# Keys from centred rows, the first banks rebuilt, and every second mask of layer 0 on VectorE

**Profile.** How to read it: one execution, slowest core, us unless ns; L and a number is a source line. 1 busy time by engine, 2 the same in 40 slices (tenths; PEclk the granted TensorE clock), 3 DMA queues, 4 the chain that set the end, 5 groups by cost and what they waited for, 6 DMA issues and landing times.

```text
span 361.3 us, 9792 instructions
## 1 busy us (share of the span) xinstructions
PE 339.6 (94%) x4062; PEld 298.6 (83%) x4062; DVE 277.0 (77%) x663; ACT 229.9 (64%) x290; POOL 90.2 (25%) x116
## 2 busy tenths in 40 slices
PE   8399999999988999999999999999999999999991
PEld 5289999944435677779999999999999999899991
DVE  2988999898988899995553232357979979979995
ACT  4999799399998899880000000026989849899630
POOL 8425392622233000000000000122103523203432
PEclk9859999999999999999999999999999999999997
DMA  8999920000000000000000000000000000000001
GB/s 143 106 149 107 107 23 2 3 1 2 0 1 2 2 3 0 2 2 2 4 3 2 2 4 2 2 2 4 0 2 3 2 3 2 0 2 3 2 29 31
DMA packets 5835, 6.81 MB, mean 19 GB/s; under 512 B 416, under 2 KB 5280, under 8 KB 5792
## 3 DMA queue, kind: packets, MB, share of 16 engines
q0 software_dynamic: 4352, 4.20, 12.5%
q1 hardware_dynamic: 1296, 1.73, 1.4%
q10 hardware_dynamic: 144, 0.26, 0.2%
HBM read 18.24 MB, written 0.52 MB: 52 GB/s over the span
## 4 chain that ended last, share of the span: by engine, by line
PE 56%; DVE 17%; ACT 15%; issue 7%; POOL 3%; POOLq 0%; ACTq 0%; DVEq 0%
PE psum L1872 22%; PE psum L1648 14%; ACT prob L571 8%; PE psum L1848 8%; ACT prob L677 4%; PE psum L1881 4%; PE psum L1880 3%; DVE prob L1112 2%; DVE prob L980 2%; DVE prob L1130 2%; DVE y L1165 1%; DVE prob L1121 1%; DVE stats L883 1%; POOL rstd L421 1%; PE psum L1521 1%
## 5 line engine op out<-in xcount | busy, mean ns | idle before, releaser
L1648 PE MATMUL psum<-prob 128*128 128x195 bf16 x1536 | 142.6, 252 | 7.0 <-DVE prob L462 6.0
L1648 PEld LDWEIGHTS psum<-prob 128*128 128x128 fp8e4 x1536 | 136.7, 97 | 9.1 <-issue 6.5
L571 ACT ACTIVATE prob<-r_row,sd 128x1024 int8<-128x1024 f32 x96 | 101.6, 1136 | 0.2
L1872 PE MATMUL psum<-val,prob 128*128 128x128 f16 x1536 | 87.3, 218 | 0.0
L1872 PEld LDWEIGHTS psum<-val,prob 128*128 128x128 f16 x1536 | 86.6, 97 | 0.1
L523 ACT ACTIVATE xT<-psum 128x256 f32<-128x256 f32 x12 | 4.5, 378 | 80.4 <-PE psum L1550 80.4
L1880 PE MATMUL psum<-adj,hide 128*128 128x512 fp8e4 x128 | 48.5, 379 | 1.5 <-ACT xT L689 0.6
L1881 PE MATMUL psum<-r_row 72*128 72x512 bf16 (+1 forms) x128 | 48.6, 380 | 0.0
L419 POOL TENSOR_SCALAR v<-mv 128x4 f32<-128x4 f32 (+1 forms) x13 | 5.4, 419 | 159.4 <-DVE mv L890 159.4
L941 DVE TENSOR_REDUCE e<-psum 128x256 f32<-128x512 f32 x12 | 8.3, 691 | 43.6 <-PE psum L1872 43.6
L1112 DVE TENSOR_TENSOR prob<-prob,adj 128x512 int32<-128x512 int32 x48 | 34.3, 721 | 5.0 <-ACT prob L571 4.7
(11 more groups left out here) (124 smaller groups left out, 369.9 us busy)
## 6 DMA issues: line engine op xcount, KB each, us to landing
adj<-adj_t POOLq DMA_DIRECT2D x16, 256.0 KB, 22.2
x<-x_rows SPq DMA_DIRECT2D x1, 512.0 KB, 6.8
out_rows<-x SPq DMA_DIRECT2D x3, 128.0 KB, 1.8
wts<-weights SPq DMA_DIRECT2D x1, 278.0 KB, 3.8
xT<-x_turned ACTq DMA_DIRECT2D x1, 256.0 KB, 3.3
xT<-x_turned SPq DMA_DIRECT2D x1, 256.0 KB, 3.5
wts<-weights SPq DMA_DIRECT2D x1, 131.0 KB, 3.1
out_rows<-x SPq DMA_DIRECT2D x2, 64.0 KB, 1.7
```

The lines of the kernel that those rows point to most:

```text
L571: act.activation(signs[:, gs, jt, :], r_row[:, gs, :], ACT.Sign, bias=sd[:, al, jt, 1:2]).then_inc(signs_ready, 1)
L1648: last = pe.matmul(pair_sums(n)[:, t, m, :], mask[m][:, g, jt, i * PART:(i + 1) * PART], upper[al][:, jt, m].rearrange("p k f -> p (k f)") ...
L1872: last = pe.matmul(product_sums(k, q), prob16[:, g, jt, a, q * PART:(q + 1) * PART], val16[:, (n + 1) % 2, jt, 0:HALF], start=(q == 0 and ...
```

**Starting point.**

| what | value |
|---|---|
| median of 3 runs | 363.72 us (363.3 to 363.94) |
| the profiled execution's own time | 363.13 us |
| its span | 361.3 us |
| TensorE busy | 339.6 us (94%) |
| VectorE busy | 277.0 us (77%) |
| ScalarE busy | 229.9 us (64%) |
| GpSimd busy | 90.2 us (25%) |
| granted clock, 10 to 20 us and 20 to 30 us | 0.77 and 0.72 of full |
| ScalarE busy, 60 to 70 us | 4.58 of 10 us |

**Reference program.**

```python
def _L0_gnn_ref(inputs, adj, W, a):              # L2 and L3 have the same shape
    Wh = inputs @ W
    e = (Wh @ a_src)[:, None] + (Wh @ a_dst)[None, :]
    e = jnp.where(e > 0, e, ALPHA * e)
    attention = softmax(jnp.where(adj > 0, e, NEG_BIG), axis=1)
    return elu(attention @ Wh)

def _L1_gnn_ref(h, adj, w_k, w_q):
    h = h - h.mean(axis=-1, keepdims=True)
    h = h / jnp.maximum(norm(h, axis=-1, keepdims=True), EPS)
    k, q = h @ w_k, h @ w_q
    a_att = softmax(k @ q.T / sqrt(8), axis=-1)
    a = adj * a_att
    a = a / a.sum(axis=-1, keepdims=True)
    return (a + (a @ a) @ (a @ a) / 6 + (a @ a) / 2) @ h   # the four-term series, told in short

x = _layernorm(x + _L0_gnn_ref(x, adj, ...))
x = _layernorm(x + _L1_gnn_ref(x, adj, ...))
...
```

**Modification.**

- The key path turns and multiplies the centred rows as they are; the scale to unit length is applied afterwards by VectorE while it reads the keys out of PSUM (`scaled_keys_dve` in place of `keys_act`). The unit rows are still made, for the product.
- The first banks of PSUM are dealt out anew: row spreads use banks 0 and 1 in turn, the values banks 7, 4, 6, 5, and small sums move to bank 7.
- All 16 second masks of layer 0 are made by VectorE and none by GpSimd.
- The maxima of groups 2 and 3 are split by VectorE, those of 0 and 1 by GpSimd.
- The lists of TensorE, VectorE and ScalarE are reordered from the start to the end of the first product. Ahead of the first unit VectorE's list now has the first group's pieces, and masks 1 to 3 come after them; ScalarE spreads rows 2 and 3 ahead of signs 1 and on.

```diff
         def wh(al, g):
-            bank = (MISC, TR, SRC, 3)[g] if al == 0 else MISC
+            bank = (MISC, TR, WH, SRC)[g] if al == 0 else MISC
         def first_row_bank(g):
-            return psum[:, (WH, 0, 1, WH)[g], :]
+            return psum[:, g % 2, :]
-        SECOND_BY_DVE = [tuple(range(8)), ...]
+        SECOND_BY_DVE = [tuple(range(16)), ...]
+        MAX_BY_DVE = (2, 3)
+        FIRST_NORMS_BY_ACT = 0
...
             bounds_pool(pool)
-            masks_pool(pool, 0, 8, 12)
             length_norm_pool(pool, 0)
-            masks_pool(pool, 0, 12, 13)
             split_rows(pool, 0)
-            masks_pool(pool, 0, 13, 16)
...
-            max_parts_pool(pool, 0)
-            max_parts_pool(pool, 1)
-            max_parts_pool(pool, 2)
-            max_parts_pool(pool, 3)
+            max_parts(pool, 0, m_step)
+            max_parts(pool, 1, m_step)
...
-        def keys_act(act, g):
-            act.wait_ge(kq_done, g + 1)
-            if g > 0:
-                act.wait_ge(stacks_ready, g)
-            act.activation(kq[:, 0], keys_bank(), ACT.Copy).then_inc(kq_read, 1)
+        def scaled_keys_dve(dve, g):
+            b = norm_at(0, g) % 2
+            dve.wait_ge(kq_done, g + 1)
+            dve.wait_ge(length_ready, g + 1)
+            if g > 0:
+                dve.wait_ge(stacks_ready, g)
+            dve.scalar_tensor_tensor(out=kq[:, 0], in0=keys_bank(), scalar=float(F) ** -0.5,
+                                     in1=rstd[:, b, 1, :].unsqueeze(2).to_broadcast([PART, GT, 2 * E]),
+                                     op0=ALU.mult, op1=ALU.mult).then_inc(kq_read, 1)
...
         def turn_h_pe(pe, g):
+            b = norm_at(0, g) % 2
             if g > 0:
                 pe.wait_ge(kq_read, g)
-            else:
-                pe.wait_ge(wnorm_ready, 1)
-            turn_pe(pe, turn_at("h", g), y, g, hn_ready, g + 1)
+                pe.wait_ge(xT_ready, g)
+            pe.wait_ge(centered_ready, g + 1)
+            for q in range(GP):
+                two = h[:, b, 2 * q:2 * q + 2, :].rearrange("p t f -> p (t f)")
+                last = pe.transpose(turn_bank()[:, q * PART:(q + 1) * PART], two, ident[:, :])
+            last.then_inc(tr_done, 1)
...
             masks_dve(dve, 0, 0, 1)
+            values_in_pieces(dve, 0, 0, 0)
             second_dve(dve, 0, 0, 1)
-            values_in_pieces(dve, 0, 0, 0)
+            values_in_pieces(dve, 0, 0, 1)
             hide_dve(dve, 0)
-            values_in_pieces(dve, 0, 0, 1)
+            last_piece(dve, 0, 0)
             values_in_pieces(dve, 0, 1, 0)
             values_in_pieces(dve, 0, 2, 0)
             values_in_pieces(dve, 0, 3, 0)
+            values_in_pieces(dve, 0, 1, 1)
             masks_dve(dve, 0, 1, 3)
             second_dve(dve, 0, 1, 3)
-            last_piece(dve, 0, 0)
             masks_dve(dve, 0, 3, 4)
...
-            signs_act(act, 0, 1, 4)
             spread_act(act, 0, 2)
             spread_act(act, 0, 3)
-            signs_act(act, 0, 4, 13)
+            signs_act(act, 0, 1, 5)
+            hide_act(act, 1)
+            signs_act(act, 0, 5, 16)
...
-                        pe.wait_ge((row_ready, scaled_ready, scaled_ready)[p], (3, NG, NG - 1)[p])
+                        pe.wait_ge((row_ready, dmax_ready, scaled_ready)[p], (NG, 1, NG)[p])
...
-            stay_warm_pe(pe, 4)
-            unit_pe(pe, 0, (1,), 0)
             later_wa_pe(pe)
-            unit_pe(pe, 0, (2, 0), 0)
+            stay_warm_pe(pe, 7)
+            unit_pe(pe, 0, (0, 1, 2), 0)
+            unit_pe(pe, 0, (0, 2, 1), 1)
+            unit_pe(pe, 0, (0, 1, 2), 2)
+            unit_pe(pe, 0, (1, 2), 3)
+            unit_pe(pe, 0, (2,), 4)
             wnorm_pe(pe)
```

More of the change, by code:

```diff
@@ L330, in wait_second, with parts_before @@
             engine.wait_ge(second_ready if second_by_dve(al, u) else mask1_ready, seconds(al, u))
+        def parts_before(g):
+            return sum((m in MAX_BY_DVE) == (g in MAX_BY_DVE) for m in range(g))
         def hidden_by_act(u):
@@ L399, in keys @@
                 n += 1
+                engine.wait_ge(step, n)
                 if a < 2:
-                    engine.wait_ge(step, n)
                     engine.tensor_tensor(kq[:, a + 1], kq[:, a], kq_part[:, a], ALU.subtract).then_inc(step, 1)
                     n += 1
[L404 to L407, removed]
                 engine.tensor_copy(ks[:, :, a, :, :], kq_part[:, a, :, 0:E].unsqueeze(2).to_broadcast([PART, GT, 3, E]))
@@ L579, in normalize_act @@
             for q in range(GT):
-                last = act.activation(x[:, g * GT + q, :], y[:, g * GT + q, :], ACT.Copy, scale=rstd[:, b, 0, q:q + 1])
+                last = act.activation(x[:, g * GT + q, :], h[:, b, q, :] if layer == 0 else y[:, g * GT + q, :], ACT.Copy, scale=rstd[:, b, 0, q:q + 1])
             last.then_inc(x_act_ready, 1)
@@ L823, in _ @@
             turned_act(act, turn_at("h", 2), 2)
             stack_act(act, 1)
-            keys_act(act, 2)
-            for n in range(1, 4):
+            max_act(act, 1)
+            max_act(act, 2)
+            exp_act(act, 0, 3)
+            for n in range(3, 6):
                 max_act(act, n)
-            exp_act(act, 0, 3)
             stack_act(act, 2)
-            for n in range(4, 10):
+            for n in range(6, 10):
                 max_act(act, n)
             turned_act(act, turn_at("h", 3), 3)
-            max_act(act, 10)
@@ L834, in _ @@
-            max_act(act, 11)
-            keys_act(act, 3)
-            for n in range(12, 16):
+            for n in range(10, 16):
                 max_act(act, n)
             stack_act(act, 3)
-            for n in range(16, 27):
+            for n in range(16, 28):
                 max_act(act, n)
             turned_max_act(act, 0)
-            for n in range(27, 32):
-                max_act(act, n)
+            max_act(act, 28)
+            max_act(act, 29)
             turned_max_act(act, 1)
-            exp_pair_act(act, 0)
+            max_act(act, 30)
@@ L846, in _ @@
+            max_act(act, 31)
             turned_max_act(act, 2)
[L847 to L853, removed]
+            for n in range(0, 6, 2):
                 exp_pair_act(act, n)
@@ L856, in _ @@
                 part_pair_act(act, n + 1)
[L857 to L865, removed]
+            exp_pair_act(act, 6)
+            turned_max_act(act, 3)
+            exp_pair_act(act, 7)
+            exp_pair_act(act, 8)
+            part_pair_act(act, 7)
+            for n in range(9, 15, 2):
                 exp_pair_act(act, n)
@@ L868, in _ @@
                 exp_pair_act(act, n + 1)
+            for n in range(15, 31, 4):
+                exp_pair_act(act, n)
+                exp_pair_act(act, n + 1)
+                part_pair_act(act, n)
                 exp_pair_act(act, n + 2)
+                part_pair_act(act, n + 2)
                 exp_pair_act(act, n + 3)
-                part_pair_act(act, n + 2)
             exp_pair_act(act, 31)
@@ L1138, in rows_dve @@
             dve.wait_ge(pair_read, 2 * k + (2 if half is None else half + 1))
+            if al == 0 and g > 1:
+                dve.wait_ge(tr_done, g - 1)
+                if norm_by_act(g - 2):
+                    wait_x(dve, g - 2)
             dve.wait_ge(c0_ready, k + 1)
@@ L1456, in _ @@
             lower_max_dve(dve, 1)
-            max_dve(dve, 25)
             join_max_dve(dve, 2)
-            max_dve(dve, 26)
-            max_dve(dve, 27)
+            for n in range(25, 28):
+                max_dve(dve, n)
             turned_max_dve(dve, 2)
+            lower_max_dve(dve, 2)
             max_dve(dve, 28)
-            lower_max_dve(dve, 2)
+            max_parts(dve, 2, m_step_dve)
             for n in range(29, 32):
@@ L1469, in _ @@
             rest_pair_dve(dve, 0)
+            rest_pair_dve(dve, 1)
+            part_pair_dve(dve, 2)
             lower_max_dve(dve, 3)
-            part_pair_dve(dve, 2)
-            for n in range(1, 4):
+            rest_pair_dve(dve, 2)
+            max_parts(dve, 3, m_step_dve)
+            part_pair_dve(dve, 4)
+            for n in range(3, 6):
                 rest_pair_dve(dve, n)
-            for n in range(4, 8, 2):
-                part_pair_dve(dve, n)
+            part_pair_dve(dve, 6)
@@ L1476, in _ @@
+            rest_pair_dve(dve, 6)
+            part_pair_dve(dve, 8)
+            for n in range(7, 10):
                 rest_pair_dve(dve, n)
-                rest_pair_dve(dve, n + 1)
-            part_pair_dve(dve, 8)
-            rest_pair_dve(dve, 8)
+            part_pair_dve(dve, 10)
             product_sums_dve(dve, 0, 0)
-            rest_pair_dve(dve, 9)
-            part_pair_dve(dve, 10)
+            rest_pair_dve(dve, 10)
+            part_pair_dve(dve, 12)
             product_rows_dve(dve, 0, 0)
-            for n in range(10, 18, 4):
+            for n in range(11, 14):
@@ L1485, in _ @@
                 rest_pair_dve(dve, n)
-                part_pair_dve(dve, n + 2)
```

(143 more changed lines are left out.)

217 lines of the change are left out of this document (97 added, 120 removed).

**Effect.** The edit saved 0.72% of the run time.

| | before | after |
|---|---|---|
| median | 363.72 us (5 runs, 362.73 to 363.94) | 360.79 us (5 runs, 360.61 to 361.3) |
| ratio of the runs | 1 | 0.9928, 95% interval 0.9912 to 0.9944 |
| profiled execution: its time, its span | 363.13 us, 361.3 us | 360.61 us, 358.8 us |

The change makes the kernel faster, by 2.6 us as the ratio has it (0.0072 of 363.7 us). That is inside the range of the prediction and a little under half of the 5.4 us that its sum gave. From the page of the kernel after: span, busy time by engine, the granted clock in 40 slices, and the chain that ended last, by engine and by line.

A forecast was written before the change was run, and what follows sets the result against it. It took TensorE's first-layer matmuls, then the maxima on ScalarE and VectorE, as limits. 4.4 us from the start, less 1 us VectorE load, plus 2 us last split made 5.4 us: 358.3 us, range 353.5 to 362.8 us.

The forecast's parts named there:

- the 5.4 us that its sum gave: Whole kernel: 4.4 us from the start, less 1 us for VectorE's load, plus 2 us from the last split.
- TensorE should start near 14 us: Layer 0 start: VectorE finishes the first group's pieces ahead of masks 1 to 3, so TensorE starts earlier than 18.40 us.
- some nine steps instead of three: Layer 0 on TensorE: steps done by 24 us, six more than before, at 0.73 us each.
- About 4.4 us: Start of layer 0: six extra TensorE steps times 0.73 us, expected to arrive at the end of the kernel.
- signs and masks pace TensorE up to 24 us: Start of layer 0: after the early start, signs and masks set TensorE's pace, with some nine steps by 24 us.
- VectorE's load: VectorE: second masks 5.2 us, scaling keys some 1 us, splits 1.5 us; net 2 to 3 us more, 1 us in the sum.
- The stalls: VectorE beside GpSimd's masks: slow operations, such as a 0.20 us cast taking 1.25 us, total about 5 us and should vanish.
- The idle time that was to absorb the load: VectorE between 20 and 106 us: about 7 us idle; the rival case took 5 us as able to absorb new work.
- The strongest way to the other side: VectorE bounds the whole stretch, stalls mostly hidden, 7.7 us of new work less 5 us idle: about 366.4 us; slower had chance 0.10.
- The last split: Split of maxima on GpSimd, ended at 112 us with TensorE waiting: 1.5 to 2 us shorter, 2 us in the sum.
- some 1 us for scaling keys: VectorE's added work for scaling keys, counted only as a cost of some 1 us.
- more if the clock recovers earlier: Start of layer 0: gain beyond about 4.4 us if TensorE's granted clock recovers earlier; no size given.

**Why the prediction was right in direction and wrong in size.**

The main cause, outright: a lead of seven steps that TensorE wins at the start (about 5 us) is capped by the load of the adjacency, whose last units land one every 2.49 us up to 48.1 us (48.5 us in other runs), and by what VectorE does behind the last unit's mask: layer norm, second mask, centring. In four executions, with the mask at 46.74, 48.49, 48.60 and 49.37 us, TensorE's turn of rows started 3.01 us after it each time. With only half of the last four units loaded the kernel took 358.63 us in place of 360.79 us, and mask, turn and last step of layer 0 came 1.75 us earlier. With the first step moved 4.5 us later again, the kernel took 360.94 us: the early start by itself had no worth. What is left of the gain, 2.6 us, is made by three things at that cap and behind it: keys from centred rows (1.9 us lost with them undone, 362.79 us), maxima split on VectorE (1.1 us lost with them undone, 362.17 us), and little work of TensorE at the lower clock (1.3 to 1.9 us lost when the clock fell for longer and the first step came late, 362.27 us; with the late step alone nothing was lost). These don't add up, since the first and the third lie on two paths to the same point, and a loss on either shows in full. The lower clock was never tried together with the early start.

Part of the chain behind the last mask is the order of VectorE's list and not a need of the data. The layer norm that follows the mask is that of the first group of rows, which doesn't use the last unit: its last input, an exponential of ScalarE, was ready by 45.9 us. Whether it would pay to place this layer norm ahead of the mask was not tried.

Point by point:

- "TensorE should start near 14 us" and "some nine steps instead of three" by 24 us: right. It started at 14.44 us and had ten steps.
- "About 4.4 us", taken as arriving at the end: this is the step that failed. The prediction priced a lead at its source and carried it through. It said that signs and masks pace TensorE up to 24 us, and did not ask when the last unit of data arrives. The lead was 2.4 us at the last step of layer 0 and 0.8 us at the first exponential. The profile before had the sign: the row of DMA in the 40 slices of the span was busy through the first five, up to 45 us, and into the sixth, and the last mask started at 48.35 us. In the kernel after it hardly moved (48.49 us). TensorE had enough other steps queued in the kernel before to hide it.

```profile
DMA  8999920000000000000000000000000000000001
```

```profile
48.35 0.69 DVE L1112 TENSOR_TENSOR prob<-prob,adj 128x512 int32<-128x512 int32 x1
```

- VectorE's load, 2 to 3 us more and priced at 1 us of time: smaller than forecast, and the price did not show. Eight more masks at 0.71 us, two splits and four scalings cost its busy time only 1.0 us net (277.0 to 278.0 us). The stalls went, as forecast: up to 112 us the first masks fell from 0.75 to 0.69 us each, the casts of the keys from 0.36 to 0.23 us. The idle time that was to absorb the load was read too small: VectorE idled 9.2 us between 20 and 106 us in the kernel before, not about 7 us. With the second masks put back on GpSimd, a first mask took 1.77 us in place of 0.68 us beside them, and the kernel took 361.45 us, the same or slightly slower. The strongest way to the other side, that VectorE's new work would come through, did not happen. The Trainium skill, SBUF — State Buffer, section "Who interferes with whom", says that VectorE and GpSimd share one pair of ports under an exclusive lock; the trace agrees, with the key cast of 0.20 us that took 1.25 us while a mask of GpSimd ran.
- The last split "1.5 to 2 us shorter": right in kind, too large. Putting the splits back cost 1.1 us (0.7 us by the trace of that run), and moving them in the kernel before, at full clock, gave 1.3 us.
- Keys from centred rows: the prediction had only their price, "some 1 us for scaling keys", and no gain. That is its second miss, in the other direction. TensorE's turn of rows waits for the rows directly behind the last masks (centred at 51.02 us, turned at 51.50 us), and with the scaling ahead of it again it came at 53.11 us.
- The clock: "more if the clock recovers earlier" was said and not priced. The granted clock of TensorE from 20 to 24 us, in the windows view (stretch, its length, TensorE busy and count, clock, DMA share, GB/s), kernel before, then kernel after:

```profile
20.00:24.00 4.00, 4.00 (x23) 0.50 1.10 198
```

```profile
20.00:24.00 4.00, 2.97 (x32) 1.00 1.08 202
```

TensorE stood still in the kernel before for 6.03 us up to 18.40 us; the granted clock fell to half (1.2 of 2.4 GHz) in this pause and stayed there from 16 to 25 us. The full clock alone gave that kernel 0.5 us (363.01 us). Its turn of rows came 1.75 us earlier, but its last mask waited for the same arrival, VectorE's operations behind it were slow beside GpSimd's masks (a cast of the keys took 1.27 us), and TensorE then stood 1.00 us for the keys' stacks. That it takes both, the clock and a shorter path behind the last mask, is read from these traces; no run added just these two to the kernel before.

So two errors partly cancel: the 4.4 us at the start lie mostly beyond the cap, and the shorter path to the keys, worth 1.9 us, was not in the sum. That the time fell inside the stated range is in part luck.

Still open: the worth of the second masks on VectorE is between 0 and 0.7 us and was not measured more finely, and how much of the rest is due to the new order of the lists by itself was not tried. Why the last of the lead, from 2.4 to 0.8 us, is lost in the pass over the maxima is read from the trace only: ScalarE, the limit there, waits 0.7 us for a maximum of VectorE and 0.2 us for TensorE in the kernel after and makes one more copy of 0.6 us ahead of the first exponential.

**What to carry to other kernels.**

A head start is worth only what lies between it and the next fixed arrival: before pricing an earlier start, find the time at which the last piece of data lands and what must still run behind it, even if no engine waits for it in the profile before. Where two paths reach one point at nearly the same time, speed up both: one alone showed next to nothing here (0.5 us). Work that scales a result can often move behind a matmul: here it costs VectorE 0.22 us a group there, in place of a copy of 0.23 us by ScalarE, and leaves the path that feeds the matmul.

**What the runs showed of the hardware.**

- The load of the adjacency keeps its pace whatever the compute engines do: a unit of 2048 x 2048 / 16 int32 values, 1.05 MB read, lands every 2.49 us, which is 421 GB/s read. It was slower from 20 to 24 us, where other loads move too (202 GB/s moved in all in the windows view, against 105 to 107 GB/s around it), and in the run with the splits back on GpSimd two masks that waited for their units started 3.23 us apart. With half of each of the last four units left out, the last one landed at 43.8 us in place of 48.1 us. The Trainium skill, DMA: Bandwidth & Descriptors, section "Specifications", gives 435 GB/s as the ceiling of the fabric to SBUF. The trace's 421 GB/s is near that figure only if the bytes read are counted; written to SBUF it is a quarter, 105 GB/s, and no run here shows which side sets the pace.
- The lower clock outlasts the pause. The kernel before was granted 0.50 from 16 us, within its 6.0 us without work, up to 25 us, more than 6 us after TensorE had resumed at 18.40 us. With seven idle matmuls in place of four, and the later weights' small matmuls ahead of them, a pause of 4.95 us up to 18.91 us cost less: the mean from 20 to 24 us was 0.80, in the windows view of the run with the late start:

```profile
20.00:24.00 4.00, 4.00 (x40) 0.80 1.09 205
```

- Casts and subtractions of GpSimd on 128 x 4 elements took anything from 0.20 to 1.13 us beside a busy VectorE; the same splits on VectorE took 0.17 to 0.18 us each.
